# Two mixture-of-experts stages: later weights split within the large slots, next rows turned a chunk later, and row tables by fp32r one-hot products

**Trace summary.** The page is one execution under the profiler, slowest core; times in us unless marked ns, Lnnn a source line. Parts: engine busy times, 40 slices in busy tenths (PEclk is TensorE's granted clock), DMA queues, the critical chain, the costliest instruction groups (busy, mean ns, idle before and its releaser), DMA issues. The chain is left out here.

```text
span 5475.5 us, 88995 instructions
## 1 busy us (share of the span) xinstructions
PE 5031.0 (92%) x29544; PEld 4253.9 (78%) x29544; DVE 3830.5 (70%) x4857; ACT 2815.3 (51%) x4625; POOL 1253.0 (23%) x1086
## 2 busy tenths in 40 slices
PE   7888967999999977499999999999995999999998
PEld 3554456999999866378888888888874999999987
DVE  3765565788778898467777777777774566666688
ACT  1111213555555555366666666666661555555576
POOL 1221022555555564001010110101010111111011
PEclk9899987999999999599999999999996999999999
DMA  1000015888888996455555454555432776676697
GB/s 68 24 0 23 15 72 219 271 275 279 274 268 276 299 355 245 150 188 179 165 203 172 163 204 162 176 174 192 162 130 86 256 207 197 198 201 202 197 307 255
DMA packets 312668, 1025.31 MB, mean 187 GB/s; under 512 B 34097, under 2 KB 51889, under 8 KB 310865
## 3 DMA queue, kind: packets, MB, share of 16 engines
q1 hardware_dynamic: 265536, 879.65, 47.6%
q0 software_dynamic: 47056, 144.73, 9.2%
HBM read 908.12 MB, written 120.59 MB: 188 GB/s over the span
## 5 line engine op out<-in xcount | busy, mean ns | idle before, releaser
L1470 DVE TENSOR_TENSOR experts_a_wlo<-experts_a_raw,experts_a_whi 128x1024 fp32r<-128x1024 f32 x483 | 741.1, 1544 | 169.4 <-ACT experts_a_whi L1424 157.8
L1470 DVE TENSOR_TENSOR experts_b_wlo<-experts_b_raw,experts_b_whi 128x1024 fp32r<-128x1024 f32 x483 | 587.7, 1224 | 202.8 <-ACT experts_b_whi L1424 186.7
L1424 ACT ACTIVATE experts_a_whi<-experts_a_raw 128x1024 fp32r<-128x1024 f32 x483 | 510.1, 1056 | 237.3 <-PE experts_a_down_bank L1547 133.2
L1424 ACT ACTIVATE experts_b_whi<-experts_b_raw 128x1024 fp32r<-128x1024 f32 x483 | 510.3, 1057 | 207.5 <-PE experts_b_down_bank L1547 115.4
L1545 PE MATMUL experts_a_up_bank<-experts_a_xhi,experts_a_whi 128*128 128x256 f32 x1792 | 510.9, 285 | 6.6 <-DVE experts_a_wlo L1470 5.3
L1545 PE MATMUL experts_b_up_bank<-experts_b_xhi,experts_b_whi 128*128 128x256 f32 x1792 | 508.0, 283 | 3.0 <-DVE experts_b_wlo L1470 3.0
L1546 PE MATMUL experts_a_up_bank<-experts_a_xlo,experts_a_whi 128*128 128x256 f32 x1792 | 507.9, 283 | 0.0
L1547 PE MATMUL experts_b_up_bank<-experts_b_xhi,experts_b_wlo 128*128 128x256 f32 x1792 | 507.8, 283 | 0.0
L1546 PE MATMUL experts_b_up_bank<-experts_b_xlo,experts_b_whi 128*128 128x256 f32 x1792 | 507.8, 283 | 0.0
L1547 PE MATMUL experts_a_up_bank<-experts_a_xhi,experts_a_wlo 128*128 128x256 f32 x1792 | 507.7, 283 | 0.0
L2274 DVE SCALAR_TENSOR_TENSOR groups_xc<-groups_proj_bank,groups_cvec,groups_xc 128x511 f32<-128x511 f32 (+2 forms) x576 | 427.7, 747 | 37.7 <-ACT groups_xc L2159 16.0
(11 more groups left out here) (466 smaller groups left out, 12890.5 us busy)
## 6 DMA issues: line engine op xcount, KB each, us to landing
experts_a_raw<-in_experts SPq DMA_DIRECT2D x483, 512.0 KB, 5.5
experts_b_raw<-in_experts SPq DMA_DIRECT2D x483, 512.0 KB, 4.4
groups_wp<-wsplit SPq DMA_DIRECT2D x320, 512.0 KB, 3.8
wsplit<-experts_a_wtwo POOLq DMA_DIRECT2D x132, 512.0 KB, 5.4
groups_L<-cum_rows SPq DMA_DIRECT2D x128, 512.0 KB, 3.8
groups_wo<-wsplit SPq DMA_DIRECT2D x128, 512.0 KB, 5.7
experts_a_wraw<-in_wall POOLq DMA_DIRECT2D x132, 256.0 KB, 6.5
rwkv_h<-in_x SPq DMA_DIRECT2D x4, 1024.0 KB, 6.6
```

Of the source, the lines that this page charges most:

```text
L1424: act.activation(whi[r][:, :], raw[c][:, :], ACT.Copy).then_inc(s_hi[r], 1)
L1470: return dve.tensor_tensor(out=out, in0=whole, in1=hi.bitcast(F32), op=ALU.subtract)
```

**Old kernel.**

| | us |
|---|---|
| median of 3 runs | 5484.47 (5479.87 to 5486.04) |
| the profiled execution's own time | 5476.97 |
| its span in the profile | 5475.5 |
| PE busy | 5031.0 (92%) |
| DVE busy | 3830.5 (70%) |
| ACT busy | 2815.3 (51%) |
| POOL busy | 1253.0 (23%) |

**Computes.**

```python
router_probs = jax.nn.softmax(x_flat @ gate_w, axis=-1)
topk_w, topk_idx = jax.lax.top_k(router_probs, 2)
topk_w = topk_w / jnp.sum(topk_w, axis=-1, keepdims=True)
...                                   # rows sorted by expert
h = silu(ragged_dot(x_rep_sort, w1, group_sizes))
h = h * ragged_dot(x_rep_sort, w3, group_sizes)
out_sort = ragged_dot(h, w2, group_sizes)
out = jnp.einsum('tkd,tk->td', out_rep, topk_w)
```

**Patch.** The 132 splits move to the first 15 large slots: nine in each of slots 0 to 13, six in slot 14, none in slot 15 or the small slots. In small slots the next rows are turned after chunks 16 and 17 instead of 15 and 16, in both expert stages. In the routing the one-hot products become fp32r; the share is given as a high part and a rest, so that `units_of` has three columns for each unit instead of two, and there are 40 units instead of 39.

```diff
-UNITS_SORTED = SORTED // P
+UNITS_SORTED = SORTED // P + SORTED // P % 2
...
-    units_of = sb("units_of", [P, 2, TILES, 2, U])
-    at_lane = sb("at_lane", [P, 2, TILES, P])
+    units_of = sb("units_of", [P, 2, TILES, 3, U], F32R)
+    at_lane = sb("at_lane", [P, 2, TILES, P], F32R)
...
+            step(dve.tensor_copy(share_hi[:, :, :], share[:, :, :]))
+            own.done(dve.tensor_tensor(out=share_lo[:, :, :], in0=share[:, :, :], in1=share_hi[:, :, :].bitcast(F32),
+                                       op=ALU.subtract))
...
-                for m, value in enumerate((token[:, :], share[:, :, k])):
+                for m, value in enumerate((token[:, :], share_hi[:, :, k].bitcast(F32), share_lo[:, :, k])):
                     dve.tensor_tensor(out=units_of[:, k, :, m, :], in0=reached[:, k, :, 0:U],
                                       in1=bc(value, [P, TILES, U]), op=ALU.mult).then_inc(s_units, 1)
...
-            found, their_share = B.bank(key)[:, 0:U], B.bank(key)[:, U:2 * U]
-            own.done(dve.tensor_copy(row_share[:, :], their_share))
+            found, hi, lo = (B.bank(key)[:, U * m:U * m + U] for m in range(3))
+            own.done(dve.tensor_copy(first[:, :], hi))
...
+            own.done(dve.tensor_tensor(out=row_share[:, :], in0=lo, in1=first[:, :], op=ALU.add))
...
-                    last = pe.matmul(B.bank(key)[:, 0:2 * U], at_lane[:, k, n, :],
+                    last = pe.matmul(B.bank(key)[:, 0:3 * U], at_lane[:, k, n, :],
...
     def x_turn(kind):
-        o = 2 * PAIRS + (kind == SMALL)
+        o = 2 * PAIRS + 2 * (kind == SMALL)
         return {o: 0, o + 1: 1}
...
-    BUFS = 3
+    BUFS, TIMES, SPLITS, LAST_TIMES = 3, 3, 14, 2
...
-                TIMES = 2
-                assert count == BUFS * TIMES * (SLOTS - 1)
+                assert count == BUFS * TIMES * SPLITS + BUFS * LAST_TIMES and SPLITS < FULL - 1
...
-                    if split:
-                        for k in range(TIMES):
-                            split_later(s * TIMES + k, not (last and k == TIMES - 1), not (first and k == 0))
+                    for k in range(times):
+                        split_later(s * TIMES + k, not (last and k == times - 1), not (first and k == 0))
                     add(s, i, kind)
...
-            slot(0, 0, LARGE, LARGE, first=True)
-            with pool.Fori(1, FULL - 1) as s:
-                slot(s, s, LARGE, LARGE)
+            if split:
+                slot(0, 0, LARGE, LARGE, TIMES, first=True)
+                with pool.Fori(1, SPLITS) as s:
+                    slot(s, s, LARGE, LARGE, TIMES)
+                slot(SPLITS, SPLITS, LARGE, LARGE, LAST_TIMES, last=True)
+                for s in range(SPLITS + 1, FULL - 1):
+                    slot(s, s, LARGE, LARGE)
+            else:
+                with pool.Fori(0, FULL - 1) as s:
+                    slot(s, s, LARGE, LARGE)
             slot(FULL - 1, FULL - 1, LARGE, SMALL)
-            with pool.Fori(0, SINGLES - 2) as i:
+            with pool.Fori(0, SINGLES - 1) as i:
                 slot(i + FULL, i, SMALL, SMALL)
-            slot(SLOTS - 2, SINGLES - 2, SMALL, SMALL, last=True)
             slot(SLOTS - 1, SINGLES - 1, SMALL, None)
```

More of the change, by code:

```diff
@@ L882, in moe_route @@
     reached = sb("reached", [P, 2, TILES, U + 1])
-    units_of = sb("units_of", [P, 2, TILES, 2, U])
-    at_lane = sb("at_lane", [P, 2, TILES, P])
+    units_of = sb("units_of", [P, 2, TILES, 3, U], F32R)
+    at_lane = sb("at_lane", [P, 2, TILES, P], F32R)
+    share_hi = sb("share_hi", [P, TILES, 2], F32R)
+    share_lo = sb("share_lo", [P, TILES, 2])
+    first = sb("first", [P, U])
     none = sb("none", [P, U])
@@ L1155, in _ @@
                 pe.wait_ge(s_lane, k + 1)
-                pe.wait_ge(s_units, 2 * k + 2)
+                pe.wait_ge(s_units, 3 * k + 3)
                 for n in range(TILES):
-                    last = pe.matmul(B.bank(key)[:, 0:2 * U], at_lane[:, k, n, :],
+                    last = pe.matmul(B.bank(key)[:, 0:3 * U], at_lane[:, k, n, :],
                                      units_of[:, k, n, :, :].rearrange("p m u -> p (m u)"),
@@ L1380, in split_later, with slot @@
                             load_later(j + BUFS, r)
-            def slot(s, i, kind, later, first=False, last=False):
+            def slot(s, i, kind, later, times=0, first=False, last=False):
                 if later:
```

**Estimate beforehand.** The prediction took VectorE, the DMA queues and TensorE as nearly full in small slots, with room in large ones. Its terms, -59 + 5 - 10 - 6 = -70 us, led from 5484 to 5414 us, range 5397 to 5440.

**After the run.** The edit saved 1.0% of the run time.

| | before | after |
|---|---|---|
| median | 5482.17 us (4 runs, 5474.57 to 5486.04) | 5426.65 us (4 runs, 5414.67 to 5431.25) |
| ratio, 95% interval | | 0.9897 (0.9882 to 0.9913) |
| the profiled execution's own time | 5476.97 us | 5414.67 us |
| its span | 5475.5 us | 5413.0 us |

A forecast was written before the change was run, and what follows sets the result against it.

The forecast's parts named there:

- Small slots of the first stage: First expert stage, small slots: with the splits moved out they become like the second stage's, -59 us.
- Large slots: First expert stage: nine splits instead of six fit GpSimd's idle time and the gather's spare time, +5 us for 14 slots.
- Later turn: Small slots, both stages: one chunk later the last hidden rest should be there, at most 17 us, counted as -10.
- One-hot products in fp32r: Both routings: products about twice as fast, last half starting later for VectorE's third operand; -3 us each, -6 in all.
- The strongest way to a slower end: Large slots: DMA near its limit at 275 GB/s, three more splits cost 8.5 us a slot, about 5528 us; little weight.

**Why the prediction was right in direction and range, and where it failed.**

The main cause of the 55.5 us is that the weight splits left the small slots. With them put back alone, the first stage's small slots took 291.0 us, and 224.9 with the change, 66.1 us apart. Most of it was GpSimd's arithmetic for the splits: with that left out and their transfers kept, 46.1 of the 66.1 us were gone. The arithmetic cost time in two ways, which no run separates. It lengthened VectorE's rest of a weight chunk from 1224 to 1629 ns, and the first three small slots took 41.7 to 43.3 us instead of 33.9. And it filled GpSimd's own queue: with the splits back GpSimd needed some 47 us a small slot, and TensorE waited 19.2 us for gathered rows at the last four of its six turns. The transfers alone still cost 20.0 us, with ScalarE waiting for raw weights at 407 GB/s. The prediction had named VectorE, the DMA queues and TensorE as nearly full in the small slots, but not GpSimd's queue, and that is also what it missed in the large ones.

The operations of VectorE that slow down are told apart by the profile of the change. Large slots of the first stage, with splits (mean ns after the busy us):

```profile
L1481 DVE TENSOR_TENSOR experts_a_wlo<-experts_a_raw,experts_a_whi 128x1024 fp32r<-128x1024 f32 x307 | 481.4, 1569 | 115.3 <-ACT experts_a_whi L1435 112.5 <-DVE experts_a_ys L1523 0.3
L1481 DVE TENSOR_TENSOR experts_a_alo<-experts_a_a,experts_a_ahi 128x512 fp32r<-128x512 f32 x101 | 120.0, 1188 | 71.8 <-ACT experts_a_ahi L1457 71.8
L1499 DVE TENSOR_TENSOR experts_a_a<-experts_a_up_bank,experts_a_u 128x512 f32<-128x512 f32 x101 | 68.7, 680 | 0.1
```

and of the second, without:

```profile
L1481 DVE TENSOR_TENSOR experts_b_wlo<-experts_b_raw,experts_b_whi 128x1024 fp32r<-128x1024 f32 x314 | 384.7, 1225 | 166.7 <-ACT experts_b_whi L1435 162.5
L1481 DVE TENSOR_TENSOR experts_b_alo<-experts_b_a,experts_b_ahi 128x512 fp32r<-128x512 f32 x105 | 72.5, 691 | 151.6 <-ACT experts_b_ahi L1457 151.6
L1499 DVE TENSOR_TENSOR experts_b_a<-experts_b_up_bank,experts_b_u 128x512 f32<-128x512 f32 x105 | 71.7, 683 | 0.1
```

The rests, which read two tiles in SBUF, go from 1225 to 1569 and from 691 to 1188 ns; the product that reads one operand from a TensorE bank stays (683 and 680 ns). The Trainium skill, GPSIMD Engine Reference, section Key points, says that GpSimd shares its SBUF interfaces with VectorE and contends with VectorE instructions that have two SBUF inputs; these rows agree.

Point by point:

- Small slots of the first stage, put at -59 us because they would become like those of the second: right. With the turn where it was before, they took 234.6 us instead of 294.7, 60.1 less. (The 66.1 us above are the same splits taken out after the turn was moved; the turn gave 3.7 us with the splits in and 9.7 without.)
- Large slots, put at +5 us: this is the step that failed; they lost 31.2 us. The prediction said that GpSimd is idle for most of the rest of the slot, that it may lag by an us or two per slot, and that the gather has 20 us to spare. It took an engine that is not busy for one that is free. GpSimd had only 13.66 us of waiting for finished rows to give, and three more splits take 3 x 5.42 = 16.3; most of its other idle time is the wait for the added rows to land, 6.3 us in a slot before and up to 8.6 after, in which it may not gather or split. So it needed 65.0 us a slot against 61, 4 us of lag each. The 20 us to spare were there: only when the lag had reached 24.3 us, in the sixth slot, did TensorE wait for gathered rows, and from then on it waited 28.0 us in seven slots. That the queue, and not the load on VectorE or the DMA, did it is shown by two runs with the same 132 splits in the large slots: with GpSimd's loop written out alone (5.05 instead of 5.43 us a split, medians) the large slots took 953.9 us, and with the splits laid nine, nine, nine, six in the loop 952.9 us. Their times were 5394.56 and 5393.26 us, some 30 us below the change.
- Later turn (the next rows one chunk later in small slots), put at -10 us for both stages: right in kind, half the size. Undone alone it cost 9.7 and 9.6 us, and the time was 5446.08 us. The whole wait of 1.4 us a slot came back and a little more; VectorE and the queues, for which the sum was cut, gave no limit once the splits were gone.
- One-hot products in fp32r, put at -6 us: 8.3 us less in the two routings, so right in kind and somewhat too small. The products took 3.64 us a half instead of about 7, and VectorE's third operand delayed the second half by 1.63 us only.
- The strongest way to a slower end, DMA traffic that cannot rise over 275 GB/s in a large slot, did not come: over 64 us with nine splits the queues moved 308 GB/s and TensorE was busy all of the time.

In sum -60 +31 -20 -8 = -57 us. The sum had two errors, +26 us in the large slots and about -12 in the turn and the products, and the second took away almost half of the first. That the time still lay well inside the range was in part luck.

**What to carry to other kernels.**

Before work is moved to an engine that "has room", add up that engine's own queue for one turn of the loop, with the waits that its order forces on it; if the sum is above the period of the engine that sets the pace, the lag grows every turn and becomes a wait once the spare time is gone, even where no busy share looks full. Where it was only just above, as here, it was enough to give every fourth turn less of the work, or to take a third of a microsecond of wait from each item. And price moved work by its place: six splits cost 0.7 us in a large slot of the kernel before and about 10 us in a small one, and nine in a large slot cost nothing more where GpSimd kept pace (953.9 against 957.6 us for all of them).

**What the runs showed of the hardware that was not expected.**

- On GpSimd the wait between a split's last operation and its store took 0.30 us where the slots were written out and 0.68 us or a little more in the loop, also within one kernel. Over nine splits that decided whether the queue kept up. That the loop's register in the wait is the reason is likely, but was not tested by itself.
- In small slots without the arithmetic of the splits the queues moved 407 GB/s, where the other runs' small slots had 338 (no splits) and 366 (with it). The Trainium skill, SBUF — State Buffer, section SBUF: two separate sides, gives about 436 GB/s for the DMA ports; the run came near and ScalarE waited for weights.
- After a wait of 5.29 us for gathered rows TensorE's granted clock was 0.80 of full speed over the next 10 us, a mean of its two levels of 1.2 and 2.4 GHz: products of 512 columns followed one another at 0.43 us and then, from 1628 us on, at 0.23.
